# The nonzero count of a graph kernel: folded once per slot of two chunks in place of once per chunk

### Which function is being tuned?

```python
sim = tanh(adj * adj)
filt = sim * (adj > 0)
vals, idx = top_k(filt, 350)            # per row; rows with fewer nonzeros keep them all
nnz = sum(filt != 0, axis=1)
keep = arange(350)[None, :] < nnz[:, None]
new_adj = zeros_like(filt).at[rows, idx].set(where(keep, vals, 0.0))
h2 = tanh(x @ W_proj + b_proj)
feat = relu(new_adj @ (h2 @ W_gcn) + b_gcn)
out = layernorm(x + feat)
```

### What does the change do?

The fold runs once for both chunks of a slot, at the odd chunk: 16 instructions of 512 columns into one PSUM bank, where each chunk had 8 instructions of 512 columns and a bank of its own. Each instruction reads one strip of 512 neighbouring columns where it read two strips of 256. ScalarE counts 512 sums per slot where it counted 1024, and does so at the even chunk that follows, one chunk sooner than before. Four folds may be ahead of their counts (before, two slots). GpSimd's wait for a slot is restated in slots.

```diff
-            act.sem_inc(f_counted, 2)
+            act.sem_inc(f_counted, 4)
...
-            def count_folded(k):
-
-                act.wait_ge(folded, k + 2)
-                sums = work[:, k % 4:k % 4 + 2, :].rearrange("p s n -> p (s n)")
-                S.activation(sums, sums, ACT.Sign, accum_out=f_count[:, k // 2:k // 2 + 1]).then_inc(f_counted, 1)
+            def count_folded(n):
+
+                act.wait_ge(folded, n + 1)
+                sums = work[:, n % 4, :]
+                S.activation(sums, sums, ACT.Sign, accum_out=f_count[:, n:n + 1]).then_inc(f_counted, 1)
...
-                if k % 2 == 1 and 0 <= k - 3 < LAST:
-                    count_folded(k - 3)
+                if k % 2 == 0 and 0 < k <= LAST:
+                    count_folded(k // 2 - 1)
...
-            def fold_chunk(k):
-
-                wait_squared(pe, k)
-                if k % 2 == 0:
-                    pe.wait_ge(f_counted, k // 2 + 1)
-                low = k % 2 * QUARTER
-                upper = a_tiles[:, k // 2 % A_RING, :, :].bitcast(BF16).rearrange("p i (n two) -> p i n two", two=2)
-                slices = STRIPS * QUARTER // GROUP
-                for s in range(slices):
-                    w = s % 4
-                    ins = T.matmul(work[32 * w:32 * w + 32, k % 4, :], fold_bf[:, :],
-                                   upper[:, 2 * s:2 * s + 2, low:low + QUARTER, 1], start=(s < 4), stop=(s >= slices - 4))
-                ins.then_inc(folded, 1)
+            def fold_slot(n):
+
+                wait_squared(pe, 2 * n)
+                wait_squared(pe, 2 * n + 1)
+                pe.wait_ge(f_counted, n + 1)
+                upper = a_tiles[:, n % A_RING, :, :].bitcast(BF16).rearrange("p i (n two) -> p i n two", two=2)
+                for i in range(STRIPS):
+                    w = i % 4
+                    ins = T.matmul(work[32 * w:32 * w + 32, n % 4, :], fold_bf[:, :], upper[:, i, :, 1],
+                                   start=(i < 4), stop=(i >= STRIPS - 4))
+                ins.then_inc(folded, 1)
...
-                if k < LAST:
-                    fold_chunk(k)
+                if k % 2 == 1 and k < LAST:
+                    fold_slot(k // 2)
...
-                    done = 2 * (n - A_RING + 1)
-                    if done <= LAST:
+                    done = n - A_RING + 1
+                    if done <= COUNTS:
                         pool.wait_ge(folded, done)
                     else:
-                        pool.wait_ge(a_counted, TILES * (done - LAST))
-                    pool.wait_ge(turned, done)
+                        pool.wait_ge(a_counted, 2 * TILES * (done - COUNTS))
+                    pool.wait_ge(turned, 2 * done)
```

More of the change, by code:

```diff
@@ L46, in build @@
     X_STEPS = N // GROUP
-    COUNTS = (GROUPS - 1) * CHUNKS // 2
+    COUNTS = (GROUPS - 1) * WIDES
     assert CHUNKS % 4 == 0 and GROUPS >= 4
@@ L358, in _ @@
                             AX.X, ALU.add).then_inc(bound_step, 1)
-            V.tensor_reduce(bound[:, TILES:], work[:, 5, 0:COUNTS].rearrange("p (g c) -> p g c", c=CHUNKS // 2),
+            V.tensor_reduce(bound[:, TILES:], work[:, 5, 0:COUNTS].rearrange("p (g c) -> p g c", c=WIDES),
                             AX.X, ALU.add).then_inc(bound_step, 1)
@@ L555, in _ @@
                 multiply(k)
-            pe.wait_ge(f_counted, 2 + COUNTS)
+            pe.wait_ge(f_counted, 4 + COUNTS)
             pe.wait_ge(a_counted, TILES * CHUNKS)
```

### What does the profiler show before the change?

How to read it: one execution, slowest core, us unless ns; L and a number is a source line. 1 busy time by engine, 2 the same in 40 slices (tenths; PEclk the granted TensorE clock), 3 DMA queues, 4 the chain that set the end, 5 groups by cost and what they waited for, 6 DMA issues and landing times.

```text
span 1059.3 us, 9131 instructions
## 1 busy us (share of the span) xinstructions
PE 1019.8 (96%) x3301; PEld 432.9 (41%) x3301; DVE 930.9 (88%) x458; ACT 954.8 (90%) x482; POOL 809.1 (76%) x1075
## 2 busy tenths in 40 slices
PE   7498999999999999999999999999999999999995
PEld 5353344444444344444444444444444444444432
DVE  0549989999998989999898999989899998989992
ACT  5488999999999898999989898998989899899993
POOL 3368789979887888888788888978788797879301
PEclk9799999999999999999999999999999999999998
DMA  9959898979888897988889798888979888888601
GB/s 210 290 191 320 296 307 265 315 258 316 297 280 278 275 315 237 309 294 266 280 281 315 236 309 287 275 276 278 313 242 309 281 283 276 275 304 269 228 1 32
DMA packets 174256, 282.58 MB, mean 267 GB/s; under 512 B 83456, under 2 KB 108672, under 8 KB 174208
## 3 DMA queue, kind: packets, MB, share of 16 engines
q0 software_dynamic: 147456, 269.03, 75.8%
q1 hardware_dynamic: 26752, 12.93, 4.9%
HBM read 277.17 MB, written 4.19 MB: 266 GB/s over the span
## 4 chain that ended last, share of the span: by engine, by line
PE 79%; DVE 9%; ACT 3%; issue 3%; DMA 2%; POOL 2%; SPq 1%; ACTq 0%; POOLq 0%; DVEq 0%
PE acc L532 72%; PE work L521 6%; DVE t_tiles L338 4%; DVE a_tiles L331 3%; DMA a_tiles<-in_adj 2%; ACT t_tiles L412 2%; POOL a_tiles L624 2%; ACT a_tiles L390 1%; SPq L252 1%; DVE a_tiles L333 1%; PE acc L540 1%; PE acc L505 1%; PE work L497 0%; DMA g_sb<-in_x 0%; ACT work L407 0%
## 5 line engine op out<-in xcount | busy, mean ns | idle before, releaser
L532 PE MATMUL acc<-t_tiles,g_sb 128*128 128x512 f32 x2048 | 911.3, 598 | 4.8 <-ACT t_tiles L412 4.8
L624 POOL DMA_DIRECT2D a_tiles<-in_adj x1024 | 744.3, 735 | 190.7 <-PE work L521 92.2
L338 DVE STREAM_TRANSPOSE t_tiles<-a_tiles 128x4096 f32<-128x4096 f32 x128 | 568.0, 4438 | 48.3 <-ACT a_tiles L390 48.1
L532 PEld LDWEIGHTS acc<-t_tiles,g_sb 128*128 128x128 f32 x2048 | 379.0, 190 | 490.9 <-issue 482.0
L412 ACT ACTIVATE t_tiles<-t_tiles 128x4096 f32<-128x4096 f32 x128 | 462.2, 3611 | 66.5 <-DVE t_tiles L338 66.1
L390 ACT ACTIVATE a_tiles<-a_tiles 128x4096 f32<-128x4096 f32 x105 | 378.9, 3609 | 2.9 <-DVE a_tiles L333 2.9
L333 DVE TENSOR_SCALAR a_tiles<-a_tiles 128x4096 f32<-128x4096 f32 x105 | 237.5, 2262 | 5.2 <-DMA a_tiles<-in_adj 5.2
L331 DVE SCALAR_TENSOR_TENSOR a_tiles<-a_tiles 128x4096 f32<-128x4096 f32 x23 | 100.8, 4381 | 24.0 <-DMA a_tiles<-in_adj 24.0
L521 PE MATMUL work<-a_tiles,fold_bf 128*32 128x512 bf16 x960 | 75.8, 392 | 2.7 <-ACT a_tiles L390 1.9
L600 POOL TENSOR_TENSOR o_sb<-y_sb,mean 128x512 f32<-128x512 f32 x15 | 32.9, 2193 | 39.1 <-DVE var_eps L325 38.8
L407 ACT ACTIVATE work<-work 128x1024 f32<-128x1024 f32 x60 | 60.5, 1008 | 0.0
(11 more groups left out here) (36 smaller groups left out, 107.6 us busy)
## 6 DMA issues: line engine op xcount, KB each, us to landing
a_tiles<-in_adj POOLq DMA_DIRECT2D x1024, 256.0 KB, 4.7
g_sb<-in_x SPq DMA_DIRECT2D x32, 128.0 KB, 3.4
x_sb<-in_x SPq DMA_DIRECT2D x16, 256.0 KB, 2.8
out_dram<-o_sb SPq DMA_DIRECT2D x16, 256.0 KB, 2.7
eye_sb<-in_eye SPq DMA_DIRECT2D x1, 64.0 KB, 1.8
wp_sb<-in_L_gnn_W_proj SPq DMA_DIRECT2D x1, 64.0 KB, 3.2
wg_sb<-in_L_gnn_W_gcn SPq DMA_DIRECT2D x1, 64.0 KB, 3.3
same_row_sb<-in_same_row SPq DMA_DIRECT2D x1, 64.0 KB, 2.8
```

The lines of the kernel that those rows point to most:

```text
L338: V.transpose(t_tiles[:, k % T_RING, :].rearrange("p (b i r) -> p i b r", i=STRIPS, r=32), a_chunk(k).rearrange("p i (b r) -> p i b r", r= ...
L532: ins = T.matmul(acc[:, g % 2, :], g_sb[:, c, b, :], t_tiles[:, k % T_RING, b * GROUP:(b + 1) * GROUP], start=(c == 0 and b == 0), stop=(c ...
L624: pool.dma_start(a_tiles[32 * q + j:32 * q + 32:4, n % A_RING, :, :], strips[j::4, :, at:at + RUN]).then_inc(a_loaded[n % A_RING], 16)
```

### How fast was the old version?

| | before |
|---|---|
| median of 3 runs | 1060.56 us (1060.09 to 1061.55) |
| profiled execution, its own time | 1061.04 us |
| span of the profile | 1059.3 us |
| busy: TensorE, ScalarE, VectorE, GpSimd | 1019.8, 954.8, 930.9, 809.1 us |
| multiply, L532, 2048 matmuls | 911.3 us |
| fold, L521, 960 matmuls | 75.8 us |
| count of the folds, L407, 60 | 60.5 us |
| granted clock of TensorE, mean | 0.988 of full speed |

### Did it help?

The kernel now needs 1.5% less time.

The changed kernel takes 1044.97 us (median of four runs, 1043.46 to 1045.30) against 1060.35 us for the kernel before (median of four runs too, 1060.09 to 1061.55), or 15.4 us less. The recorded ratio is 0.9852, with a 95% interval of 0.9837 to 0.9867 (the two medians alone give 0.9855). The gain is clear of the noise; it is smaller than 2%.

What follows compares the result with a forecast made beforehand. The prediction took TensorE to bound the kernel: 0.16 to 0.3 us saved per slot, some 10 to 18 us over 60 slots, off the 1060.35 us before. It gave 1045 us, range 1036 to 1055.

Steps and rivals of the forecast that it cites:

- TensorE as the bound: From 100 to 960 us TensorE sets the pace, nearly always busy, waiting 1.3 us (L412) and 7.5 us (L390) for ScalarE.
- The price of a fold: On TensorE, one chunk's fold of 8 instructions costs about 0.72 us, two cost 1.44, part paid once per burst.
- the eight instructions that join a burst: On TensorE, eight more instructions add about 0.43 us, at most 0.56, so a burst of 16 costs 1.15 to 1.28 us.
- The middle of the forecast's sum: TensorE's saving of 0.16 to 0.3 us per slot, summed to some 10 to 18 us over 60 slots.
- ScalarE's shorter count: ScalarE's count falls from 1.01 to 0.57 us, 26 us in all, off TensorE's path, keeping VectorE and ScalarE from taking over.
- The way to the other side: ScalarE counts one chunk sooner; waiting 0.2 us per slot without slack would give 1072 us; chance of slower 0.06.

### Why was the prediction right, and where a step missed?

**The main cause, shown.** TensorE sets the pace through the 15 groups with a fold, and each switch (from the multiply to a burst of fold instructions and back) costs it about 0.31 us beside the work of the instructions. The change halves the number of these switches, so a slot takes 14.95 us in place of 15.26. With only the order on TensorE changed (both chunks of a slot folded back to back, everything else as before) the kernel took 1044.22 us, against 1044.97 with the whole change and 1060.35 before. With the changed kernel's 16 fold instructions of a slot cut into two bursts, the second in the middle of the multiply, it took 1060.79 us, and with four bursts 1099.44 us.

**TensorE as the bound: right.** The forecast read it from a busy share near 100% between 100 and 960 us and from waits of a few us for ScalarE. After the change TensorE is still busy for 300.00 of 300 us between 400 and 700 us, and in the chain of work that ended last, followed back from the last instruction, the multiply is 77% of the span. That an engine is always busy would not have been enough; it is the kernels with more and with fewer switches that show the time following TensorE's steps.

**The price of a fold: right in kind, short in size.** The forecast put one chunk's fold at 0.72 us and the eight instructions that join a burst at 0.43 to 0.56 us, so that a slot would save 0.16 to 0.3 us. A slot saved 0.31 us, just beyond the favourable end. The eight instructions add 0.46 us: from its first load to the next multiply a burst of 16 takes 1.02 us, and one of 8 took 0.56. That lies within the forecast's bounds, near the lower; the upper bound was the whole length of a burst of 8, which holds part of the switch. The term that was mis-sized is the price of one fold. The forecast took the step of a chunk, 7.63 us, less a sixth of the 41.47 us that 96 multiply records span, 6.91 us. But that span counts the last record to its end, and a record lasts longer (598 ns in the mean) than the step to the next (0.43 us). Runs of 32 and of 16 records last 14.00 and 7.13 us, so 16 records add 6.87 us, and one fold, its switch included, costs 7.63 - 6.87 = 0.76 us. Then the saving is 0.76 - 0.46 = 0.30 us, as measured but for rounding.

The middle of the forecast's sum, 14 us, was low against 0.31 us x 57 slots = 17.7 us. The two profiled executions bear out the larger number: their spans differ by 17.6 us. The medians differ by 15.4 us only: the profiled execution before was 0.7 us slower than its kernel's median, the one after 1.5 us faster, and no trace shows what makes up this spread. The middle of the sum would have given some 1046.5 us, and 17.7 us some 1043. So it is luck that the forecast of 1045 us stands within 0.1 us of the median.

The trace of before held the longer burst already: its program folds the first two chunks without a multiply between, and that burst of 16 can be read there, timeline of TensorE from 60 us:

```profile
62.96 1.09 PE L521 MATMUL work<-a_tiles,fold_bf 128*32 128x512 bf16 x16 [0.73 <-issue]
63.99 7.13 PE L532 MATMUL acc<-t_tiles,g_sb 128*128 128x512 f32 x16
```

It takes 63.99 - 62.96 = 1.03 us to the next multiply, and the changed kernel's bursts take 1.02. With the 0.56 us of a burst of 8, that row gives 0.47 us for eight more instructions.

**ScalarE's shorter count: the step that missed.** The forecast got the size (0.58 us measured, 0.57 forecast, 26 us in all) and that it lies off TensorE's path. But it also held that the shorter count keeps the loop of VectorE and ScalarE from taking over. With the fold in one burst per slot and the old count of 1.01 us the time was 1044.22 us all the same, so the shorter count was not needed for this gain. With the shorter, earlier count alone, and TensorE's folds as before, the kernel took 1059.72 us, ratio 0.9994 (0.9985 to 1.0004): no difference that can be measured. The forecast took the waits of VectorE for all the room that its loop had. One of them was a wait for TensorE, for the turn back of a group's output, and it went when TensorE got faster (from 13.6 us to 2.2 us with the whole change). That this is why the loop kept up is argued and not shown. The room was small: with the old count TensorE waited for ScalarE 12.5 us between 100 and 900 us, against 3.1 us between 100 and 910 us with the whole change, and the chain that ended last went over ScalarE and VectorE (48 and 26% of the span). Whether the old count would hold back a TensorE that is faster still, no run tested.

**The way to the other side: did not come.** The forecast's strongest way to a slower kernel was that ScalarE, which counts one chunk sooner behind the fold, waits 0.2 us per slot for it. It waited 0.0 us, since the fold ends well before the count's turn (in one slot at 905.7 us, with the count at 910.7).

**What stays open.** The runs show the price of a switch, not its parts. In the changed kernel the fold's first weight load starts 0.95 us after the last one of the multiply, where loads within the multiply follow by 0.43 us, and it starts about when the multiply's last record ends (904.60 us, and 900.65 + 4.03 = 904.68 us):

```profile
903.65 0.19 PEld L530 LDWEIGHTS acc<-t_tiles,g_sb 128*128 128x128 f32 x1 [0.24 <-issue]
904.60 0.57 PEld L519 LDWEIGHTS work<-a_tiles,fold_bf 128*32 128x32 bf16 x16 [0.76 <-issue]
```

```profile
900.65 4.03 PE L530 MATMUL acc<-t_tiles,g_sb 128*128 128x512 f32 x9
```

So the array seems to empty before the fold's weights come. The Trainium skill, "TensorEngine Tiling (Array Packing)", section Tiling Modes, says that changing the tiling mode drains TensorE. The trace agrees as far as the late load shows: the multiply's records are 128*128, the fold's 128*32. A semaphore that is already met does not seem to be the price: behind the last fold six multiplies run, each with a wait of its own, and the five after the first add (41.47 - 7.13) / 5 = 6.87 us each, the length of 16 steps of the 0.43 us that the loads keep within a multiply. But the tile and the data type (f32 and bf16) change together here, and no run separated a drain from a weight load that is only not fetched ahead.

### What carries over to other kernels?

Where a saturated TensorE alternates between two shapes of matmul, count the switches: here, with the work unchanged, batching the small one paid 0.31 us for each switch saved, and spreading it lost as much. Price a step by setting its period against a stretch without the suspected work, measured from start to start and not to the end of the last record, and look for the changed form in the trace of before, which may already hold it at a border of the loop. Work taken from ScalarE, 96% busy between 100 and 400 us, bought nothing while TensorE was the one that set the pace.

### What did the runs show of the hardware that was not expected?

The price of a switch did not depend on the length of the burst: slots with one, two and four bursts, of 16, 8 and 4 fold instructions each, took 14.95, 15.25 and 15.88 us. Within a burst the instructions write to four blocks of 32 PSUM partitions in turn (128*32 in the records) and overlap, so 4, 8 and 16 of them take 0.41, 0.63 and 1.09 us, though each one lasts some 390 to 400 ns; a burst of 4 therefore takes more than a third of the time of one of 16.
